# First loads of attention issued during the routing phases, and an earlier turn of the next chunk in layer 1's projection

### Which function is being tuned?

```python
x = L0_attn_x                                   # (2, 2048, 256) float32
xn = _layernorm(x)
s = _L0_attn_ref(xn, W_Q, W_K, W_V, W_o)        # causal softmax attention
g = _silu(_L0_ffn_ref(xn, ...))                 # one expert of 8 for each token
x = x + s * g
xn = _layernorm(x)
s = _L1_attn_ref(xn, Wqkv, bqkv, Wproj, bproj)  # the same with rotary positions
g = _silu(_L1_ffn_ref(xn, ...))                 # two experts of 8 for each token
x = x + s * g
```

### What was edited?

The loads of the first two units move out of the attention phase. In layer 0 SyncE issues them in the routing phase, in layer 1 at the end of its list in the scores phase, which comes before routing. The order among them becomes stacks 0, values 0, stacks 1, values 1 (before: values 0, stacks 0, values 1, stacks 1). The buffers are opened earlier for it. The fills of the pad rows stay in the attention phase. In layer 1's projection the turn of the next chunk is emitted after the first pair and the first half of the values, and ScalarE's copy of it after `highest(c, 1)`.

```diff
@@ ScalarE, projection
                     highest(c, 1)
+                    if L and c + 1 < NCK:
+                        copy_x(c + 1)
                     middle(c, 0)
                     highest(c, 2)
                     middle(c, 1)
-                    if c + 1 < NCK:
+                    if L == 0 and c + 1 < NCK:
                         copy_x(c + 1)
@@ TensorE, projection
                     project_v(c, 0)
                     if L == 0:
                         project(c, 1)
+                    if L and c + 1 < NCK:
+                        transpose_x(c + 1)
                     project(c, 2)
                     if L:
                         project(c, 3)
-                    if c + 1 < NCK:
+                    elif c + 1 < NCK:
                         transpose_x(c + 1)
                     project_v(c, 1)
@@ SyncE, scores_of_layer1
                 sp.dma_start(gb[:, :], T.gb_dram.partition_broadcast(P)).then_inc(tab_in, 16)
+                load_first_units(T, sp)
@@ route
         with nc.Block() as block:
+            if L == 0:
+                @block.sync
+                def _(sp):
+                    load_first_units(T, sp)
+
@@ new functions
+def load_values(T, sp, m):
+    sp.dma_start(T.raw[m % 2][:, :, :], T.v_dram[m]).then_inc(T.loaded[m % 2], 16)
+
+def load_stacks(T, sp, m):
+    u = m % 2
+    for dst, which, table in ((T.qX, 0, MAIN), (T.kX, 1, MAIN), (T.qY, 0, MINOR), (T.kY, 1, MINOR)):
+        src = T.qk_dram[m % NB][which]
+        for i, parts in enumerate(table):
+            for a in range(2):
+                r = 64 * a + i * DH
+                heads = src[parts[which], m // NB * GW:m // NB * GW + GW, :]\
+                    .rearrange("(b a d) t -> a d b t", a=2, d=DH)[a]
+                sp.dma_start(dst[u][r:r + DH, :, :], heads).then_inc(T.stack_in[u], 16)
+
+def load_first_units(T, sp):
+    load_stacks(T, sp, 0)
+    load_values(T, sp, 0)
+    load_stacks(T, sp, 1)
+    load_values(T, sp, 1)
@@ SyncE, attention
                 sp.sem_inc(lift_in[0], LIFT)
                 sp.sem_inc(lift_in[1], LIFT)
-                load_unit(0)
-                load_unit(1)
                 lift(first, -1, 0)
@@ build
                 norm_project(core, T, 0, ins["x"], ins["wqkv0"], T.X)
+                open_stacks(core, T, 0, sw)
                 route(core, T, 0)
...
                 norm_project(core, T, 1, x1_dram, ins["wqkv1"], T.X)
+            open_stacks(core, T, 1, st)
             scores_of_layer1(core, T)
```

More of the change, by code:

```diff
@@ L1622, in fills_m, with open_stacks @@
         return self.maxima - self.last_m if slot == self.last_m else 1
+MAIN = ((0, 0), (0, 1), (1, 0), (1, 1))
+MINOR = ((0, 2), (2, 0))
+SIDE = (slice(0, 64), slice(64, P))
+YROWS = len(MINOR) * DH
+SMALL = (slice(0, YROWS + MR), slice(64, 64 + YROWS + MR))
+MAXROW = (YROWS, 64 + YROWS)
+STACK = 16 * 2 * 2 * NPART
+def open_stacks(core, T, L, stack):
+    sb = lambda n, s, d=F32: core.sb(f"s{L}_{n}", s, d, stack)
+    T.raw = [sb(f"raw{u}", [P, TS, GW]) for u in range(2)]
+    if L:
+        T.qX, T.kX, T.qY, T.kY = ([sb(f"{n}{u}", [P, PAIRS, S], BF16) for u in range(2)]
+                                  for n in ("qX", "kX", "qY", "kY"))
+    else:
+        in_w2 = lambda e: T.w2[:, e, :, :].rearrange("p k d -> p (k d)").bitcast(BF16)\
+            .rearrange("p (b t) -> p b t", b=PAIRS)
+        T.qX, T.kX, T.qY, T.kY = ([in_w2(NE // 2 * u + i) for u in range(2)] for i in range(4))
+    T.loaded = [core.sem(f"s{L}_loaded{u}") for u in range(2)]
+    T.stack_in = [core.sem(f"s{L}_stack_in{u}") for u in range(2)]
+def load_values(T, sp, m):
[15 more added lines that the diff above has]
+    load_values(T, sp, 1)
 def attention(core, T, L, O):
@@ L1634, in attention @@
         sem = lambda n: core.phase_sem(f"s{L}_{n}")
-        raw = [sb(f"raw{u}", [P, TS, GW]) for u in range(2)]
+        raw, qX, kX, qY, kY = T.raw, T.qX, T.kX, T.qY, T.kY
+        loaded, stack_in = T.loaded, T.stack_in
         va = [sb(f"va{u}", [P, TS, HG, 32]) for u in range(2)]
         if L:
-            qX, kX, qY, kY = ([sb(f"{n}{u}", [P, PAIRS, S], BF16) for u in range(2)] for n in ("qX", "kX", "qY", "kY"))
             pr = sb("pr", [P, NPB, CH])
         else:
-            in_w2 = lambda e: T.w2[:, e, :, :].rearrange("p k d -> p (k d)").bitcast(BF16)\
-                .rearrange("p (b t) -> p b t", b=PAIRS)
-            qX, kX, qY, kY = ([in_w2(NE // 2 * u + i) for u in range(2)] for i in range(4))
             pr = T.w1[:, NE // 2:NE, :, :].rearrange("p e k f -> p (e k f)").rearrange("p (n c) -> p n c", n=NPB)
@@ L1655, in attention @@
         psV = ps("psV", CH)
-        loaded = [sem(f"loaded{u}") for u in range(2)]
-        stack_in = [sem(f"stack_in{u}") for u in range(2)]
         pad_ok = sem("pad_ok")
@@ L1675, in attention @@
         O2 = O[:, :, :, :].rearrange("p n t c -> p (n t c)")
[L1679 to L1685, removed]
         LIFT = 16 * HG
@@ L1702, in load_unit @@
                     sp.wait_ge(staged, m + 1)
[L1703 to L1713, removed]
+                    load_values(T, sp, m)
+                    sp.wait_ge(valued, NGROUP * (m - 1) + 4)
+                    load_stacks(T, sp, m)
                 def lift(plan, n, base):
```

### What did one profiled run look like?

The page is one execution under the profiler, slowest core; times in us unless marked ns, Lnnn a source line. Parts: engine busy times, 40 slices in busy tenths (PEclk is TensorE's granted clock), DMA queues, the critical chain, the costliest instruction groups (busy, mean ns, idle before and its releaser), DMA issues. The chain is left out here.

```text
span 2933.8 us, 54276 instructions
## 1 busy us (share of the span) xinstructions
PE 2492.3 (85%) x19320; PEld 1215.7 (41%) x19321; DVE 1983.2 (68%) x3935; ACT 1718.6 (59%) x3736; POOL 654.2 (22%) x837
## 2 busy tenths in 40 slices
PE   6838999999999989999757538889899999996865
PEld 4513343333333336666534313333333333334654
DVE  6648888888888701221477557768788888845867
ACT  2305777777777853333334404667677777785862
POOL 2325111201111210000325325331011111111236
PEclk9958999999999989999988657989999999998988
DMA  6671123313302330111564360033132033002247
GB/s 200 210 125 59 24 33 49 68 59 45 52 19 34 116 139 30 32 32 32 164 220 139 110 101 30 24 58 61 28 45 52 9 45 52 2 1 89 89 125 223
DMA packets 159960, 221.81 MB, mean 76 GB/s; under 512 B 18833, under 2 KB 131345, under 8 KB 159217
## 3 DMA queue, kind: packets, MB, share of 16 engines
q1 hardware_dynamic: 134192, 159.06, 23.8%
q0 software_dynamic: 15744, 50.21, 5.4%
q10 hardware_dynamic: 9792, 9.44, 1.0%
HBM read 134.36 MB, written 83.76 MB: 74 GB/s over the span
## 5 line engine op out<-in xcount | busy, mean ns | idle before, releaser
L1954 DVE TENSOR_REDUCE s_piece<-s_psM 128x1 f32<-128x512 f32 (+3 forms) x2560 | 1383.0, 603 | 340.3 <-PE s_psM L1843 182.9
L1937 ACT ACTIVATE s_pr<-s_psS 128x512 f32<-128x512 f32 (+3 forms) x1280 | 590.1, 540 | 203.1 <-PE s_psS L1870 196.4
L1937 ACT ACTIVATE w<-s_psS 128x512 f32<-128x512 f32 (+3 forms) x1280 | 589.9, 541 | 181.5 <-PE s_psS L1870 175.0
L1843 PE MATMUL s_psM<-s_kX,s_qX 64*128 64x512 bf16 (+3 forms) x1280 | 412.1, 370 | 59.3 <-DMA s_kY<-qk 41.1
L1870 PE MATMUL s_psS<-w 64*128 64x512 bf16 (+7 forms) x2560 | 445.6, 352 | 15.9 <-DMA w<-s_rows 12.4
L1843 PE MATMUL s_psM<-w 64*128 64x512 bf16 (+3 forms) x1280 | 407.1, 365 | 54.9 <-DMA w<-qk 36.2
L1870 PE MATMUL s_psS<-s_qX,s_kX 64*128 64x512 bf16 (+3 forms) x1280 | 348.8, 358 | 24.1 <-DMA s_qY<-s_rows 20.8
L1870 PE MATMUL s_psS<-s_qY,s_kY 34*128 34x512 bf16 (+3 forms) x1280 | 350.5, 356 | 0.0
L1888 PE MATMUL s_psV<-s_pr,s_va 128*32 128x512 f32 (+3 forms) x2560 | 305.5, 550 | 19.1 <-POOL s_pr L1779 19.1
L1888 PE MATMUL s_psV<-w,s_va 128*32 128x512 f32 (+3 forms) x2560 | 302.0, 544 | 4.1 <-POOL w L1779 4.1
L1870 PEld LDWEIGHTS s_psS<-w 34*128 34x128 bf16 (+1 forms) x2560 | 174.7, 95 | 224.7 <-ACT w L1937 128.0
(11 more groups left out here) (196 smaller groups left out, 3097.1 us busy)
## 6 DMA issues: line engine op xcount, KB each, us to landing
w<-qk SPq DMA_DIRECT2D x192, 128.0 KB, 9.2
w<-in_w POOLq DMA_DIRECT2D x16, 1024.0 KB, 15.0
qk<-a_sp SPq DMA_DIRECT2D x32, 384.0 KB, 3.0
qk<-a_sp SPq DMA_DIRECT2D x96, 128.0 KB, 2.4
e_xs<-sorted SPq DMA_DIRECT2D x79, 128.0 KB, 2.1
result<-e_y ACTq DMA_DIRECT2D x36, 256.0 KB, 2.2
v<-a_vs SPq DMA_DIRECT2D x32, 256.0 KB, 3.1
s_raw<-v SPq DMA_DIRECT2D x16, 512.0 KB, 3.4
```

What stands on the lines that cost most here:

```text
L1843: x = pe.matmul(bank[:, 0:w], qX[par][side, h // 2, i * P:i * P + P], kX[par][side, h // 2, kc * CH:kc * CH + w], start=True, stop=(kc < c))
L1937: act.activation(pr[:, (HG * g + h) % NPB, a:CH], psS[slot % RS][:, a:CH], ACT.Exp, scale=float(DH) ** -0.5).then_inc(exped, plan.fills_s( ...
L1954: dve.tensor_reduce(piece[c % 2][:, i4, h, kc:kc + 1], psM[slot % RM][:, 0:w], AX.X, ALU.max, negate=True).then_inc(reduced, plan.fills_m( ...
```

### How long did it take before?

| what | before |
|---|---|
| median of three runs | 2935.19 us |
| the profiled execution, its own time | 2935.53 us |
| its span | 2933.8 us |
| granted TensorE clock, mean | 0.92 |
| PE / DVE / ACT / POOL busy | 85% / 68% / 59% / 22% |
| PE idle before the projections' matmuls (L519), put down to ScalarE's `xT` | 34.5 us |
| transfers of queries and keys into layer 0's stacks (w<-qk) | 192 of 128 KB, 9.2 us to landing |
| layer 1: first transfer of the scores phase issued at | 1666.98 us |
| layer 1: first fill of attention starts at | 1713.34 us |
| layer 1: first value copy on GpSimd, after the last fill | 1730.16 us |
| layer 1: L519 of two following chunks starts at | 1525.17 us, 1543.22 us |

### Faster or slower?

Change in run time: -0.52%.

| | before | after |
|---|---|---|
| median of the runs on one chip | 2935.19 us (5 runs, 2932.18 to 2945.6) | 2917.97 us (5 runs, 2908.06 to 2923.77) |
| ratio | | 0.9948, 95% interval 0.9924 to 0.9972 |
| span of the profiled execution | 2933.8 us | 2916.0 us |
| layer 0: routing's first copy to first score matmul | 41.0 us | 41.4 us |
| layer 1: first projection matmul to the phase's last store | 154.3 us | 146.7 us |

The stretches that the change touches give 7.6 + 2.7 - 0.4 = 9.9 us.

What follows compares the result with a forecast made beforehand. The prediction took barrier-separated phases as the path, with the fills setting attention's start and VectorE as layer 1's projection's fuller engine. It summed 0.7 + 4.1 + 12 to about 17 us saved, so 2918 us, range 2908 to 2929.

Steps and rivals of the forecast that it cites:

- Layer 0's loads: Attention's start in layer 0: SyncE's issuing holds the barrier to about 177, fills end about 194.5; gain under 1 us.
- Layer 1's loads: Attention's start in layer 1: routing and fills slip by 4.2 us, TensorE starts at 1734.4, not 1738.5; gain 4 us.
- The projection: Layer 1's projection: of VectorE's 22.8 us of waits for TensorE, the first 7.5 stays and 12 of the other 15 go.
- third term: Layer 1's projection: the 12 us that VectorE gets back from its waits for TensorE.
- The rival for slower: Barriers stretch 7 and 4 us, late values hold GpSimd, the turn delays rotation 1.0 to 1.9 us a chunk; 2952 us, 0.05.

### Why the total was met, and which steps were not

The prediction said 2918 us from three terms: 0.7 us in layer 0 and 4.1 us in layer 1 from the earlier loads, and 12 us from the earlier turn in the projection. The measured median is 2917.97 us. The main cause of the gain is the projection of layer 1, which got 7.6 us shorter (154.3 to 146.7 us): the earlier turn won 14 us between the chunks, and the new place of ScalarE's copy gave 6.6 us of it back. The earlier loads gave 2.7 us in layer 1 and took 0.4 us in layer 0.

**Layer 0's loads: right in mechanism, a small loss where a small gain was forecast.** It was predicted that SyncE needs 23 us to issue two units' transfers while routing's own work takes less, that the barrier waits for SyncE, and that the fills, which did not move, then set the start of attention, with a gain under 1 us. SyncE issued from 154.7 to 177.9, VectorE was done at 168.8, the fills began at 179.4 in place of 169.7, and the first score matmul came 41.4 us after routing's first copy, before 41.0 us. The sum had SyncE start at 153.7, 0.7 us ahead of routing's first copy; it started together with that copy. Moving only the first unit's 25 transfers early (11.5 us of issuing) took the stretch to 32.2 us and the kernel to 2902.69 us, beside 2929.42 us for the kernel before on the same chip, ratio 0.9904: the excess of issuing had eaten the gain.

**Layer 1's loads: right in mechanism, the slip sized too small.** Routing was to slip by 4.2 us and 4.1 us to remain. From the scores phase's first transfer to routing's first copy it took 27.0 us in place of 21.2 us, a slip of 5.8 us, since issuing 50 transfers took 24.7 us and not 23 (why more than in layer 0 is open), and 2.7 us remained. With the old projection and the new loads it was 2.4 us, and that kernel measured 0.9988 of the kernel before, interval 0.9972 to 1.0004.

**The projection: the failed step.** It was predicted that VectorE sets the chunk, gets back some 12 of 15 us that it waited for TensorE, and that the rest turns into other waits; the new place of ScalarE's copy of the turned rows was put at no cost. The waits for TensorE did go, from 22.8 to 3.5 us, but VectorE's waits for ScalarE grew from 16.6 to 29.8 us, and 7.6 us remained. Two further runs with the same projection agree: 147.7 us with the loads in their old place and 147.0 us with the first unit alone early, beside 153.0 us with the old projection and the new loads.

What the prediction did not see is a closed round of GpSimd and ScalarE: GpSimd sums block n, ScalarE makes its highest part and only then the middle part of block n - 1, for which GpSimd waits before its lowest part, and only behind that comes the sum of block n + 1. A turn of the round takes 3.6 us, and three of a chunk's four blocks follow each other in this way; at the fourth step, into the next chunk, GpSimd waits for VectorE. The change put the copy, 1.0 us, inside this round once a chunk. GpSimd's sums show both sides. Over the seven steps from a chunk's last sum to the next chunk's first it took 50.7 us before and 36.5 us after, 14.1 us won, more than the 12 us that the prediction gave as its net. Over the seven steps with the copy in them it took 0.9 to 1.0 us more each, 6.6 us lost. With the copy one instruction later, outside the round, the projection took 140.1 us, 6.6 us less, and the kernel 2909.43 us beside 2929.42 us. So the step that failed is the copy's place, put at nothing, and it cost 6.6 us.

The round itself cost another 12 us. With ScalarE making the middle part first, so that the round is open, the projection took 128.1 us, and the kernel 2895.01 us beside 2925.74 us for the kernel before. So VectorE was the fullest engine, but it came near to setting the chunk only with the round open.

**The sum.** The rows of the touched stretches give 9.9 us, not 17 us. The profiled spans differ by 17.8 us, but 8.8 us of that are in layer 1's attention (906.2 to 897.4 us), and layer 0's attention took 4.0 us more (870.3 to 874.3 us). Both stretches run unchanged code, and their lengths spread from kernel to kernel. Layer 1's attention took between 897.0 and 903.3 us in the five further kernels, all with unchanged attention, and 897.9 us with the old loads; layer 0's took 864.2 to 873.1 us. The lengths go along with the clock that TensorE was granted: in layer 1 it was 0.94 in the two long ones (906.2 and 903.3 us) and 0.95 in the five of 897.0 to 899.4 us, in layer 0 it was 0.96 in the two of 873.1 and 874.3 us and 0.97 in the five of 864.2 to 870.3 us. Why it was granted differently is open. The timed ratio of 0.9948, interval 0.9924 to 0.9972, is 8 to 22 us for the kernel before and holds both 9.9 and 17 us. The two parts alone gave ratios of 0.9972 (the projection) and 0.9988 (the loads), 8 and 4 us. That the median fell on 2918 us is therefore luck in the third term: the mis-sized 12 us was made up by spread.

**The rival for slower**, barriers stretched by the full excess with nothing regained, and a turn that delays the second pair, did not come. The stretch was real in both layers (the fills began 9.6 us later in layer 0), but the stacks, which had held TensorE before, now landed ahead of the fills, and that paid for it. The first values did not hold GpSimd either: its copy of them began at 196.18, right behind the last fill. Nor did the turn hold the second pair by any time that shows: VectorE waited 3.5 us for TensorE in the whole projection.

On the loads, the Trainium skill, page DMA: Bandwidth & Descriptors, section Rules for kernel authors, advises to issue a DMA early, compute, and wait late. The runs agree only as long as the issuing itself fits beside the phase's work: 25 transfers early gave a ratio of 0.9904 to the kernel before, 50 early 0.9948. The same section says that spreading transfers over several issuing engines saves issue time alone; issue time is what was short here, but no run tried that.

### What carries over to other kernels?

Before moving transfers into an earlier phase, add up the issuing engine's own time there (0.46 us each here) and compare it with the phase's work: what is over goes straight into the barrier. The fullest engine is the bound of a pipeline only if no closed round through in-order queues is longer (here 3.6 us a block between GpSimd and ScalarE, with VectorE at 14.6 us of an 18.4 us chunk); write down for each queue what stands ahead of the instruction that another queue waits for, and look at a moved instruction's new neighbours, since the same 1.0 us copy was free one place later.

### What did the runs show of the hardware?

GpSimd's sum of two float32 tiles of 128 x 512 (L425) took 1.26 to 1.32 us where it overlapped no subtraction of VectorE at L350, and 1.64 to 1.73 us where it overlapped one by over 0.5 us. VectorE's subtraction took 0.68 us, and 0.92 to 1.23 us where it began while GpSimd's subtraction (L415) still ran for some 0.4 us (0.7 us in the one of 1.23 us). Whichever began first kept its time. Four rows of the kernel with the round open show both cases:

```profile
1573.51 0.68 DVE L350 TENSOR_TENSOR a_rest<-a_rest,a_sp 128x512 f32<-128x512 f32 x1
1573.67 1.65 POOL L425 TENSOR_TENSOR a_rest<-a_rest,a_t 128x512 f32<-128x512 f32 x1 [4.41 <-DVE a_t L343]
...
1575.29 1.15 POOL L415 TENSOR_TENSOR a_sp<-a_rest,a_sp 128x512 bf16<-128x512 f32 x1
1576.02 0.96 DVE L350 TENSOR_TENSOR a_rest<-a_rest,a_sp 128x512 f32<-128x512 f32 x1
```

All of them read two operands from SBUF. The Trainium skill, page SBUF — State Buffer, section Who interferes with whom, says that a VectorE instruction with two SBUF inputs contends with a GpSimd instruction that reads SBUF. The rows agree: of two that overlapped, the later one was slower, here by some 0.4 us on GpSimd and 0.3 us on VectorE.

The fills of two partitions by 4096 bf16 values took 3.5 us each on GpSimd, 7.07 us for two, against 0.96 us for a fill of 128 partitions by 1024 float32 values. Four of them make up 14 of the 16.8 us that attention now waits for at its start. Moving them was not tried.
